# A transformer kernel on eight cores: the first feed-forward's bias moved from GpSimd to TensorE as 32-column matmuls, a third weight buffer, and the second attention's scores from 32-row matmuls

## The chip, the cores and the metric

The kernel runs on one Trainium2 chip, on all eight of its cores (two dies of four). Every core computes 256 of the 2048 output rows; the cores do not talk to each other. The metric is the device time of the slowest core, in microseconds (us), and the median over several runs.

## The reference, cut to what matters

Two batches of 1024 tokens with 256 features go through four residual blocks:

```python
x = x + xattn0(layernorm(x), ctx)     # 8 heads of 64, softmax over 16 keys of the token's own window
x = x + ffn0(layernorm(x))            # 8 groups of 256 tokens, each with its own weights:
                                      #   h1 = xg @ W1[g].T + b1[g];  h2 = h1 @ W2[g].T + b2[g]   (no nonlinearity)
x = x + xattn1(layernorm(x), ctx)     # 16 heads of 16: sigmoid(q k / 4) @ v, 64 keys
x = x + ffn1(layernorm(x))            # slots: softmax(logits), gelu MLP on 1024 slots, combine
```

Since the first feed-forward has no nonlinearity, the kernel multiplies its two matrices first: C[g] = W1[g].T @ W2[g].T (the step `fuse`), and the constant row z[g] = b1[g] @ W2[g].T + b2[g] (the bias of this document) is added to every token.

## The kernel before, in words

A core keeps all 1024 tokens of its batch, in four groups g = 0..3 of 256 tokens, because the last block needs logits over all tokens. Products that must be near float32 are split: every operand x is kept as `x_hi` (a rounded float32, type fp32r) and `x_lo` = x - x_hi, and `split3` (L291 to L293) issues three fp32r matmuls, hi by lo, lo by hi, hi by hi. ScalarE (ACT) writes the hi part out of PSUM and VectorE (DVE) the lo part, so that nearly every PSUM result passes ACT, then DVE, before TensorE (PE) can use it.

For each group the chain is: layer norm (DVE `stats`, `aggr`; GpSimd `rstd`, L443 and L445; DVE `normed`, L704), transpose on PE (`xT`, L927) into one of two PSUM banks taken in turn, the split by ACT and DVE (`xT_out`), then matmuls. The norms are called A (before the first attention), B (before the first feed-forward), C (before the second attention), D (before the last block). `scores`, `probsT`, `attend` are the first attention, `fuse` (L1050, plain float32 matmuls 128x256 on w12r, four parts k of 512 KB per group) and `ffn` the first feed-forward, `query`, `sig`, `val` (L1120), `proj` the second attention, `se` the transposed slot embeddings. From about 129 us on the last block runs, which is not touched.

The order of all steps on every engine is one hand-written list of words, `ORDER`. Each engine walks through it and issues those words that it knows, in that order; engines are strict queues, and semaphores make them wait. `xT.B.1` is PE's part of a step and `xT_out.B.1` what ACT and DVE do with its result.

The bias before: for each group GpSimd (POOL) multiplies the four parts of W2 by b1 (L422), adds the eight pieces (L429 to L437), and, after ACT has written z_hi, subtracts it (L449). `ffn` adds z_hi and z_lo by two matmuls with a matrix of ones (L1067, L1068).

The second attention's scores before: for groups 0 and 1 DMAs on the sync engine's queue stack hi and lo into tiles of 96 rows (`q_stack`, `kw`), so that one matmul (L1105) gives the three products; for groups 2 and 3 keys padded with zeros to 128 rows (`kz_hi`, `kz_lo`, made by POOL, ACT and DVE) take three matmuls per head pair through `split3`. The scores of a group come in four steps sig.g.0 to sig.g.3 on two PSUM banks in turn.

The weights w12r have two buffers: group 2 is loaded into group 0's buffer once `fuse` and the bias's product have read it.

## Time and profile before

| | us |
|---|---|
| median of 3 runs | 232.75 |
| lowest and highest of the three | 231.03, 233.32 |
| the profiled execution's own time | 231.73 |
| its span on the slowest core (core 4) | 229.9 |
| spans of the eight cores | 227.3 to 229.9 |

The profile page gives, for one core, busy time per engine, the span in 40 slices, the chain of waits that ended last, and groups of instructions. PE is the matmul row, PEld its weight loads. A matmul's duration holds its fill and drain; the pace of a stream is the distance between starts. The profiled execution's time lies 1.0 us under the median.

### The profile page before, as it was taken

The page shows a single profiled execution, that of the slowest core. Times are in us where ns is not written, and L with a number is a line of the kernel's source. Part 1 is how long each engine was busy: PE and PEld are TensorE (multiplying, and loading weights), DVE is VectorE, ACT ScalarE, POOL GpSimd, SP SyncE. Part 2 cuts the span into 40 slices and gives each one's busy share as a digit, 9 for nine tenths or more (in the row PEclk, how much of TensorE's full clock was granted, in tenths as well). Part 3 has the DMA queues.
Part 4 walks back from the last instruction along what each step waited for, and adds up shares of the span by engine and source line. Part 5 has one row for each costly group of instructions (what it writes and reads, how often), then busy time and mean ns, then how long its engine had stood idle before and what let it go on. Part 6 is the DMA issues. An engine that isn't in the chain of part 4 may idle for free.

```text
span 229.9 us, 3927 instructions; the slowest of 8 cores (227.3 to 229.9 us)
## 1 busy us (share of the span) xinstructions
PE 210.4 (91%) x1536; PEld 192.0 (83%) x1536; DVE 140.4 (61%) x269; ACT 101.2 (44%) x177; POOL 83.6 (36%) x92
## 2 busy tenths in 40 slices
PE   8559999967959999999889999999999999999995
PEld 8457879855859997887778878999999999999994
DVE  0041368889887969777765545467779456473711
ACT  2000225532343454467544877957746352343310
POOL 3016839898488989445623000000002080000000
PEclk9855589999999999999999999999999999999999
DMA  5999999735000424050013000000000000000001
GB/s 154 283 192 315 350 334 329 259 111 188 18 1 20 102 57 102 0 184 3 0 46 141 0 3 0 0 3 0 0 3 1 0 3 0 3 0 0 4 0 46
DMA packets 7653, 18.71 MB, mean 81 GB/s; under 512 B 1105, under 2 KB 3793, under 8 KB 7250
## 3 DMA queue, kind: packets, MB, share of 16 engines
q1 hardware_dynamic: 7058, 16.75, 23.1%
...
q14 instruction: 7, 0.06, 0.1%
...
## 4 chain that ended last, share of the span: by engine, by line
PE 55%; DVE 22%; ACT 9%; DMA 7%; issue 4%; POOL 2%; SPq 1%; DVEq 0%; ACTq 0%
PE psum L291 13%; PE psum L293 12%; PE psum L292 12%; PE psum L1050 8%; DMA w12r<-in_fw 7%; ACT ef L606 4%; DVE e_lo L670 4%; DVE small L838 3%; DVE lnA L704 2%; PE psum L927 2%; DVE top L873 2%; POOL small L445 2%; DVE lnB L704 2%; PE psum L966 2%; ACT e_hi L509 1%
## 5 line engine op out<-in xcount | busy, mean ns | idle before, releaser
L1050 PE MATMUL psum<-w12r 128*128 128x256 f32 x128 | 33.7, 415 | 3.0 <-DMA w12r<-in_fw 3.0
L1050 PEld LDWEIGHTS psum<-w12r 128*128 128x128 f32 x128 | 25.5, 208 | 7.1 <-DMA w12r<-in_fw 3.1
L479 POOL TENSOR_TENSOR w_lo<-w_f,w_hi 128x512 fp32r<-128x512 f32 x4 | 5.1, 1290 | 51.9 <-ACT w_hi L509 51.9
L291 PE MATMUL psum<-e_lo,xn_hi 128*128 128x256 f32 x64 | 18.4, 287 | 0.0
L291 PE MATMUL psum<-w_lo,h_hi 128*128 128x256 f32 x64 | 18.3, 286 | 0.0
L291 PE MATMUL psum<-slT_lo,w_hi 128*128 128x256 f32 x64 | 18.3, 286 | 0.0
L292 PE MATMUL psum<-slT_hi,w_lo 128*128 128x256 f32 x64 | 18.1, 283 | 0.0
L292 PE MATMUL psum<-e_hi,xn_lo 128*128 128x256 f32 x64 | 18.1, 283 | 0.0
L293 PE MATMUL psum<-slT_hi,w_hi 128*128 128x256 f32 x64 | 18.1, 283 | 0.0
L293 PE MATMUL psum<-w_hi,h_hi 128*128 128x256 f32 x64 | 18.1, 283 | 0.0
L293 PE MATMUL psum<-e_hi,xn_hi 128*128 128x256 f32 x64 | 18.1, 283 | 0.0
L292 PE MATMUL psum<-w_hi,h_lo 128*128 128x256 f32 x64 | 18.1, 283 | 0.0
L422 POOL TENSOR_TENSOR prod<-w12r,pack 128x512 f32<-128x512 f32 x16 | 16.4, 1044 | 3.7 <-DMA w12r<-in_fw 2.9
L680 DVE BATCH_NORM_STATS2 small<-xs 128x6 f32<-128x256 f32 x32 | 11.9, 414 | 7.4 <-DMA xs<-in_x 7.2
L636 ACT ACTIVATE hf<-psum 128x512 f32<-128x512 f32 x16 | 9.6, 598 | 15.2 <-PE psum L293 15.2
L291 PE MATMUL psum<-xTD_lo,se_hi 128*128 128x256 f32 (+1 forms) x44 | 15.3, 349 | 0.1
L293 PE MATMUL psum<-xTD_hi,se_hi 128*128 128x256 f32 (+1 forms) x44 | 14.6, 332 | 0.0
L292 PE MATMUL psum<-xTD_hi,se_lo 128*128 128x256 f32 (+1 forms) x44 | 14.6, 332 | 0.0
L445 POOL TENSOR_TENSOR small<-small 128x2 f32<-128x2 f32 x16 | 11.7, 728 | 6.3 <-DVE small L697 5.3
L861 DVE CAST h_hi<-hf 128x512 fp32r<-128x512 f32 x16 | 7.7, 483 | 10.2 <-ACT hf L636 10.1
L670 DVE TENSOR_TENSOR e_lo<-psum,e_hi 128x1024 fp32r<-128x1024 f32 x8 | 9.6, 1221 | 7.1 <-ACT e_hi L509 7.1
L606 ACT ACTIVATE ef<-psum,small 128x1024 f32<-128x1024 f32 x8 | 8.9, 1116 | 10.3 <-DVE small L838 10.3
...
## 6 DMA issues: line engine op xcount, KB each, us to landing
...
```

The lines of the kernel that those rows point to most:

```text
L291: nc.tensor.matmul(outp, lhs[0], rhs[1], start=start, stop=False, skip_group_check=True)
L292: nc.tensor.matmul(outp, lhs[1], rhs[0], start=False, stop=False, skip_group_check=True)
L293: return nc.tensor.matmul(outp, lhs[0], rhs[0], start=False, stop=stop, skip_group_check=True)
L422: g_.tensor_tensor(pair_of(prod[:, 2 * k * D:2 * (k + 1) * D]), pair_of(w2k), packs["b1"][:, g * OC + 2 * k:g * OC + 2 * k + 2].unsqueeze( ...
L445: g_.tensor_tensor(sc["rs" + ch], sc["ve" + ch], sc["mhalf"][:, 0:2], ALU.pow).then_inc(rs_ready[ch], 1)
L606: a_.activation(ef[m % 3][:, :], pair(("L", m)), ACT.Exp, bias=sc["ncol"][:, m:m + 1], accum_out=sc["zcol"][:, m:m + 1]).then_inc(l_exp, 1)
L636: a_.activation(hf[j % 2][:, :], bank[4 + j % 2], ACT.Gelu).then_inc(g_act, 1)
L670: v_.tensor_tensor(dst, src, f(hi), ALU.subtract).then_inc(done, 1)
L680: v_.bn_stats(sc["bn" + ch][:, 6 * u:6 * u + 6], xs[:, (2 * g + u) * D:(2 * g + u + 1) * D]).then_inc(bn_done[ch], 1)
L704: v_.tensor_scalar(lnx[ch][:, u * D:(u + 1) * D], xs[:, (2 * g + u) * D:(2 * g + u + 1) * D], sc["mv" + ch][:, 2 * u:2 * u + 1], sc["rs" + ...
L861: v_.tensor_copy(h_hi[j][:, :], hf[j % 2][:, :]).then_inc(g_hi, 1)
L1050: last = mm(bank[5][:, m * D:(m + 1) * D], w12r[g % 2][:, w1c + m * P:w1c + (m + 1) * P], w12r[g % 2][:, w2c:w2c + D], start=c == 0 and m ...
```

## The change

1. The bias goes to PE as a pseudo-norm called Z. `b1z` is a tile of zeros with b1 in every 32nd column (POOL clears it, one DVE copy fills it at the start). `xT.Z.g` issues eight float32 matmuls with 32 weight columns (L872 in the new kernel), four to each of two rounds over the four 32-row strips of a PSUM bank, and one (L874) that adds b2. They take a turn in the two banks of the transposes. `xT_out.Z.g` is a 128x256 copy to z_hi on ACT and a subtraction to z_lo on DVE. POOL's products, sums and z_lo are gone.
2. The scores of the second attention are computed straight from q_hi, q_lo, kc_hi, kc_lo: for each 32-row strip three fp32r matmuls (L1042 in the new kernel), with neighbours in the stream on different strips and different banks. A group has two steps, sig.g.0 and sig.g.1, of 12 matmuls each, which fill both banks. The stacking DMAs, the padded keys and their copies are gone. `val` now waits for all four sigmoids of its group.
3. w12r gets a third buffer, so that group 2's weights wait for nothing and group 3's wait for group 0.
4. The sync engine's loads became words of `ORDER`, in the order they had. A few waits were added (`normed` on the last transposes, `xT_out` on the last reader of its tile). Otherwise `ORDER` is kept, with `xT.Z.g` after `fuse.g.3` and `xT_out.Z.g` near it.

```diff
-STACKED = 2
 WPARTS = 4
+WBUFS = 3
...
-bias.0.3 bias_sum.0.0 bias_sum.0.1 stats.A.2 xT.A.1 fuse.0.3 aggr.A.2 stats.A.3 softmax.0 softmax_sum.0 xT_out.A.1 softmax_rec.0
...
+scores_max.0 fuse.0.2 ld_w.2.2 scores_out.0 stats.A.2 xT.A.1 fuse.0.3 xT.Z.0 xT_out.A.1 ld_w.2.3 aggr.A.2 stats.A.3 softmax.0
+softmax_sum.0 xT_out.Z.0 softmax_rec.0 heads_v_lo rstd.A.2 l1_keys softmax_out.0 probsT.0 csplit.0 scores.1 probsT_out.0 wqo
...
+softmax_sum.2 attend.1 fuse.1.3 xT.Z.1 xT_out.B.0 ld_w.3.3 xT_out.Z.1 attend_out.1 stats.B.1 wqo_lo se_scale xT.A.3
...
+rstd.B.2 fuse.2.3 xT.Z.2 xT_out.Z.2 se_out.2 normed.C.1 xT.C.1 normed.B.2 attend.3 xT_out.C.1 se.3 attend_out.3 xT.B.2 query.1
...
+xT_out.C.2 val.0.1 fuse.3.3 xT.Z.3 xT_out.Z.3 xT.B.3 sig_out.1.0 val_out.0.1 xT_out.B.3 proj.0 proj_out.0 csplit.3 query.2
...
-        w12r = [place(f"w12r{i}", 2 * OC * D, 77 + 16 * i) for i in range(2)]
-        prod = place("prod", OC * D, 117)
+        w12r = [place(f"w12r{i}", 2 * OC * D, kb) for i, kb in enumerate((77, 93, 145)[:WBUFS])]
+        b1z = place("b1z", GROUPS * OC * PC, 117)
...
-                if g >= 2:
-                    sp.wait_ge(w_used, 4 * (g - 2) + k + 1)
-                    sp.wait_ge(z_prod, 4 * (g - 2) + k + 1)
-                sp.dma_start(w12r[g % 2][:, part], fw[g, k]).then_inc(in_w[g % 2][k], 16)
+                if g >= WBUFS:
+                    sp.wait_ge(w_used, 4 * (g - WBUFS) + k + 1)
+                    sp.wait_ge(xT_psum, XT_TURN["Z", g - WBUFS] + 1)
+                sp.dma_start(w12r[g % WBUFS][:, part], fw[g, k]).then_inc(in_w[g % WBUFS][k], 16)
...
-            def bias(g, k):
-
-                w2k = w12r[g % 2][:, (4 * k + 2) * D:(4 * k + 4) * D]
-                pool.wait_ge(in_pack, 16)
-                pool.wait_ge(in_w[g % 2][k], 16 * (g // 2 + 1))
-                if k == 0 and g >= 1:
-                    pool.wait_ge(z_step, 4 * g)
-                pair_of = lambda t: t.rearrange("p (c n) -> p c n", c=2)
-                g_.tensor_tensor(pair_of(prod[:, 2 * k * D:2 * (k + 1) * D]), pair_of(w2k), packs["b1"][:, g * OC + 2 * k:g * OC + 2 * k + 2].unsqueeze(2).to_broadcast([P, 2, D]),
-                                 ALU.mult).then_inc(z_prod, 1)
-
-            def bias_sum(g, i):
-
-                if i == 0:
-                    pool.wait_ge(z_prod, 4 * g + 4)
-                    g_.tensor_tensor(prod[:, 0:4 * D], prod[:, 0:4 * D], prod[:, 4 * D:8 * D], ALU.add).then_inc(z_step, 1)
-                    return
-                pool.wait_ge(z_step, 4 * g + 1)
-                g_.tensor_tensor(prod[:, 0:2 * D], prod[:, 0:2 * D], prod[:, 2 * D:4 * D], ALU.add).then_inc(z_step, 1)
-                pool.wait_ge(z_step, 4 * g + 2)
-                g_.tensor_tensor(prod[:, 0:D], prod[:, 0:D], prod[:, D:2 * D], ALU.add).then_inc(z_step, 1)
-                pool.wait_ge(z_step, 4 * g + 3)
-                pool.wait_ge(in_b2, 16)
-                g_.tensor_tensor(z[g % 2][:, :], prod[:, 0:D], z0[:, g * D:(g + 1) * D], ALU.add).then_inc(z_step, 1)
+            g_.memset(b1z[:, :], 0.0).then_inc(consts, 1)
...
                 act.wait_ge(xT_psum, XT_TURN[ch, g] + 1)
+                if ch == "Z":
+                    if g >= 2:
+                        act.wait_ge(b_out, g - 1)
+                    copy(z_hi[g % 2][:, :], xT_bank(ch, g)[:, 0:D], xT_hid)
+                    return
+                if ch != "D" and g >= 1:
+                    act.wait_ge(xT_used[ch], g)
...
+                if g >= 1:
+                    dve.wait_ge(xT_psum, XT_TURN[ch, g - 1] + 1)
...
+                if ch == "Z":
+                    low(z_lo[g % 2][:, :], xT_bank(ch, g)[:, 0:D], z_hi[g % 2][:, :], xT_lod)
+                    return
...
+            def bias():
+                dve.wait_ge(consts, 5)
+                v_.tensor_copy(b1z[:, :].rearrange("p (c n) -> p c n", n=PC)[:, :, 0], packs["b1"]).then_inc(b1z_ready, 1)
...
+            def bias(g, n):
+
+                pe_.wait_ge(xT_lod, n - 1)
+                if g == 0:
+                    pe_.wait_ge(b1z_ready, 1)
+                    pe_.wait_ge(in_b2, 16)
+                for k in range(WPARTS):
+                    pe_.wait_ge(in_w[g % WBUFS][k], 16 * (g // WBUFS + 1))
+                for c in range(OC):
+                    rows, w2c = slice(PC * (c % 4), PC * (c % 4 + 1)), (4 * (c // 2) + 2 + c % 2) * D
+                    mm(xT_bank("Z", g)[rows, 0:D], b1z[:, (g * OC + c) * PC:(g * OC + c + 1) * PC], w12r[g % WBUFS][:, w2c:w2c + D],
+                       start=c < 4, stop=4 < c, skip_group_check=True)
+                mm(xT_bank("Z", g)[0:PC, 0:D], ident[:, 0:PC], z0[:, g * D:(g + 1) * D], start=False, stop=True, skip_group_check=True).then_inc(xT_psum, 1)
...
-            def sig_(g, j):
-
-                n = 4 * g + j
-                if g >= STACKED:
-                    pe_.wait_ge(q_lod, g + 1)
-                    pe_.wait_ge(kz_done, 8)
-                elif j < 2:
-                    pe_.wait_ge(q_in[g % 2][j], 6 * 16 * (g // 2 + 1))
-                if n == 0:
-                    pe_.wait_ge(kw_in, 12 * 16)
+            def sig_(g, half):
+
+                pe_.wait_ge(q_lod, g + 1)
+                if g == 0 and half == 0:
+                    pe_.wait_ge(kc_lod, 1)
                     pe_.wait_ge(x_ready["B"], GROUPS)
-                elif n == 1:
                     pe_.wait_ge(se_lod, 4)
                 else:
-                    pe_.wait_ge(s_sig, n - 1)
-                for i in range(2):
-                    m = 2 * j + i
-                    if g >= STACKED:
-                        last = split3(bank[6 + j % 2][:, i * GT:(i + 1) * GT], both(kz_hi, kz_lo, m * P, P),
-                                      both(q_hi[g % 2], q_lo[g % 2], m // 4 * GT, GT), True, True)
-                        continue
-                    last = mm(bank[6 + j % 2][:, i * GT:(i + 1) * GT], kw[0:3 * PC, m * P:(m + 1) * P],
-                              q_stack[g % 2][0:3 * PC, m * GT:(m + 1) * GT], start=True, stop=True, skip_group_check=True)
-                last.then_inc(s_psum, 1)
...
-                pe_.wait_ge(s_sig, 4 * g + 2 * ct + 2)
+                pe_.wait_ge(s_sig, 4 * g + 4)
```

What this does to the queues, at two places. First DVE and ACT at the end of the third `fuse`, where C.1 is the next layer norm that PE waits for. DVE before:

```order
L680 BN_STATS small<-xs 128x6 x2
L670 TENSOR_TENSOR pT_lo<-psum,pT_hi 128x256
L688 BN_AGGR small<-small 128x2 x4
L816 SCALAR_TENSOR_TENSOR se_lo<-psum,small,se_hi 128x512
L704 TENSOR_SCALAR lnC<-xs,small 128x256 x2
L704 TENSOR_SCALAR lnB<-xs,small 128x256 x2
```

and in the changed kernel:

```order
L604 BN_STATS small<-xs 128x6 x2
L594 TENSOR_TENSOR pT_lo<-psum,pT_hi 128x256
L612 BN_AGGR small<-small 128x2 x4
L594 TENSOR_TENSOR z_lo_76<-psum,z_hi_74 128x256
L749 SCALAR_TENSOR_TENSOR se_lo<-psum,small,se_hi 128x512
L630 TENSOR_SCALAR lnC<-xs,small 128x256 x2
L630 TENSOR_SCALAR lnB<-xs,small 128x256 x2
```

The copy z_lo now stands ahead of se_lo and of lnC, which used to follow each other directly. ACT at the same place before:

```order
L509 ACTIVATE q_hi_93<-psum 128x512
L509 ACTIVATE pT_hi<-psum 128x256
L569 ACTIVATE se_hi<-psum,small 128x512
L509 ACTIVATE xT_hiC<-psum 128x512
L509 ACTIVATE c_hi_68<-psum 128x512
```

and in the changed kernel:

```order
L438 ACTIVATE q_hi_89<-psum 128x512
L438 ACTIVATE pT_hi<-psum 128x256
L438 ACTIVATE z_hi_74<-psum 128x256
L503 ACTIVATE se_hi<-psum,small 128x512
L438 ACTIVATE xT_hiC<-psum 128x512
L438 ACTIVATE c_hi_69<-psum 128x512
```

z_hi now stands ahead of se_hi; it reads PSUM that PE fills behind the 12 matmuls of `fuse`. PE there before:

```order
L1050 MATMUL psum<-w12r_65 128x256 x12
L927 MATMUL psum<-pack,lnC 128x128 x4
```

and in the changed kernel, with the nine new matmuls between `fuse` and the transposes of C.1:

```order
L995 MATMUL psum<-w12r_67 128x256 x12
L872 MATMUL psum<-w12r_67,b1z 32x256 x8
L874 MATMUL psum<-z_73,pack 32x256
L858 MATMUL psum<-pack,lnC 128x128 x4
```

The second place is ACT after the last part of the last `fuse`, before (o_hi is the attention output that `proj.0` on PE waits for):

```order
L509 ACTIVATE xT_hiC<-psum 128x512
L592 ACTIVATE sig_89<-psum 128x512
L509 ACTIVATE o_hi<-psum 128x512
L509 ACTIVATE xT_hiB<-psum 128x512
L509 ACTIVATE c_hi_69<-psum 128x512
L509 ACTIVATE z_hi_76<-z_74 128x256
```

and in the changed kernel:

```order
L438 ACTIVATE xT_hiC<-psum 128x512
L438 ACTIVATE z_hi_75<-psum 128x256
L516 ACTIVATE sig_85<-psum 128x512
L438 ACTIVATE o_hi<-psum 128x512
L438 ACTIVATE xT_hiB<-psum 128x512
L438 ACTIVATE c_hi_70<-psum 128x512
```

z_hi has moved from behind c_hi to ahead of the sigmoid and of o_hi.

## Rows read from the trace of the kernel before

**Rows 1.** The page of core 4: engines' busy time, granted clock and DMA share in 40 slices.

```profile
PE 210.4 (91%) x1536; PEld 192.0 (83%) x1536; DVE 140.4 (61%) x269; ACT 101.2 (44%) x177; POOL 83.6 (36%) x92
...
PEclk9855589999999999999999999999999999999999
DMA  5999999735000424050013000000000000000001
```

**Rows 2.** Waits of PE: line, releaser, us in total, times, longest.

```profile
PE psum L1050 <- DMA w12r<-in_fw: 3.0, 1, 3.0
PE psum L1029 <- DVE probs L779: 2.0, 1, 2.0
PE psum L927 <- DVE lnC L704: 1.9, 1, 1.9
...
PE psum L927 <- DVE lnA L704: 1.2, 1, 1.2
```

**Rows 3.** PE by stretches: bounds, length, busy (instructions), granted clock, DMA share, GB/s.

```profile
60.00:70.00 10.00, 7.09 (x53) 1.00 0.01 2
70.00:80.00 10.00, 10.00 (x66) 1.00 0.27 65
```

**Rows 4.** Timeline of DVE: start, length, line, operation, shapes, idle before.

```profile
45.78 2.30 DVE L779 TENSOR_TENSOR probs<-probs,small 128x256 f32<-128x256 f32 x1
...
48.61 0.72 DVE L704 TENSOR_SCALAR lnB<-xs,small 128x256 f32<-128x256 f32 x2
...
51.13 3.16 DVE L704 TENSOR_SCALAR lnA<-xs,small 128x256 f32<-128x256 f32 x2
...
62.62 2.15 DVE L704 TENSOR_SCALAR lnC<-xs,small 128x256 f32<-128x256 f32 x2 [0.28 <-POOL small L445]
```

**Rows 5.** Timeline of POOL, the instructions beside those of rows 4.

```profile
45.21 2.59 POOL L475 TENSOR_TENSOR wqo_lo<-wqo_f,wqo_hi 128x1024 fp32r<-128x1024 f32 x1
...
50.35 3.79 POOL L462 TENSOR_TENSOR slot_s<-slot_s,small 128x1024 f32<-128x1024 f32 x2
...
62.56 1.26 POOL L432 TENSOR_TENSOR prod<-prod 128x512 f32<-128x512 f32 x1
```

**Rows 6.** Two lines of PE by source: durations, first and last start in us, forms.

```profile
L939 PE MATMUL psum<-hcT,wv0s x16: 420/422/475, 11.1 to 14.4; 128*128 128x64 f32 x16
...
L966 PE MATMUL psum<-kT,wq0s x32: 417/417/473, 21.5 to 24.7; 64*128 64x64 f32 x32
```

**Rows 7.** Timeline of PE at the places of the change; columns as in rows 4.

```profile
44.26 1.89 PE L1050 MATMUL psum<-w12r 128*128 128x256 f32 x8
...
76.63 0.60 PE L927 MATMUL psum<-pack,lnC 128*128 128x128 f32 x4
...
92.32 0.66 PE L927 MATMUL psum<-pack,lnB 128*128 128x128 f32 x4
93.52 0.38 PE L291 MATMUL psum<-wqo_lo,o_hi 128*128 128x256 f32 x1 [0.54 <-DVE o_lo L670]
93.74 0.28 PE L292 MATMUL psum<-wqo_hi,o_lo 128*128 128x256 f32 x1
93.86 0.28 PE L293 MATMUL psum<-wqo_hi,o_hi 128*128 128x256 f32 x1
...
107.34 1.07 PE L1120 MATMUL psum<-sig,vc 128*32 128x256 f32 x16
```

**Rows 8.** Timelines of ACT (two rows) and DVE: copies like those in the new chains.

```profile
66.01 0.68 ACT L569 ACTIVATE se_hi<-psum,small 128x512 fp32r<-128x512 f32 x1
66.58 0.42 ACT L509 ACTIVATE z_hi<-z 128x256 fp32r<-128x256 f32 x1
...
73.86 0.72 DVE L816 SCALAR_TENSOR_TENSOR se_lo<-psum,small,se_hi 128x512 fp32r<-128x512 f32 x1
```

**Rows 9.** PE of core 3 by stretches; columns as in rows 3.

```profile
61.50:63.00 1.50, 1.07 (x7) 0.77 0.00 0
63.00:64.50 1.50, 0.94 (x4) 0.50 0.02 5
```

More of the change, by code:

```diff
@@ L55 @@
-scores_max.1 scores_out.1 fuse.1.1 attend_out.0 softmax.1 xT.A.2 aggr.A.3 bias.1.0 bias.1.1 bias.1.2 bias.1.3 stats.B.0 aggr.B.0
-squares.0 softmax_sum.1 l1_keys_out softmax_rec.1 softmax_out.1 xT_out.A.2 fuse.1.2 squares.1 probsT.1 scores.2 rstd.A.3 rstd.B.0
-normed.B.0 probsT_out.1 xT.B.0 scores_max.2 scores_out.2 softmax.2 normed.A.3 softmax_sum.2 attend.1 fuse.1.3 xT_out.B.0
-attend_out.1 stats.B.1 wqo_lo se_scale xT.A.3 softmax_rec.2 xT_out.A.3 ffn.0 aggr.B.1 bias_sum.1.0 rstd.B.1 l1_values ffn_out.0
@@ L59 @@
-scores.3 csplit.1 softmax_out.2 stats.C.0 probsT.2 l1_values_out probsT_out.2 fuse.2.0 scores_max.3 se.0 aggr.C.0 scores_out.3
-softmax.3 normed.B.1 attend.2 rstd.C.0 normed.C.0 softmax_sum.3 xT.C.0 softmax_rec.3 attend_out.2 xT_out.C.0 softmax_out.3 se_out.0
-bias_sum.1.1 bias.2.0 xT.B.1 query.0 probsT.3 zsplit.1 xT_out.B.1 se.1 bias.2.1 se_out.1 stats.B.2 bias.2.2 ffn.1 ffn_out.1 se.2
-query_out.0 bias.2.3 bias_sum.2.0 stats.C.1 probsT_out.3 fuse.2.1 fuse.2.2 aggr.C.1 rstd.C.1 aggr.B.2 rstd.B.2 fuse.2.3 se_out.2
@@ L75 @@
[L75 to L77 removed]
+ld_pack ld_q0 ld_x.0 ld_w.0.0 ld_x.1 ld_w.0.1 ld_w.0.2 ld_w.0.3 ld_x.2 ld_x.3 ld_b2 ld_kv1 ld_w.1.0 ld_w.1.1 ld_w.1.2 ld_w.1.3
@@ new lines @@
+stats.B.0 aggr.B.0 squares.0 softmax_sum.1 l1_keys_out softmax_rec.1 softmax_out.1 xT_out.A.2 fuse.1.2 ld_w.3.2 squares.1
+probsT.1 scores.2 rstd.A.3 rstd.B.0 normed.B.0 probsT_out.1 xT.B.0 scores_max.2 scores_out.2 softmax.2 normed.A.3
+softmax_sum.2 attend.1 fuse.1.3 xT.Z.1 xT_out.B.0 ld_w.3.3 xT_out.Z.1 attend_out.1 stats.B.1 wqo_lo se_scale xT.A.3
+softmax_rec.2 xT_out.A.3 ffn.0 aggr.B.1 rstd.B.1 l1_values ffn_out.0 scores.3 csplit.1 softmax_out.2 stats.C.0 probsT.2
+l1_values_out probsT_out.2 fuse.2.0 scores_max.3 se.0 aggr.C.0 scores_out.3 softmax.3 normed.B.1 attend.2 rstd.C.0 normed.C.0
@@ L136, in build @@
         z0 = place("z0", GROUPS * D, 133)
-        z = [place(f"z{i}", D, 199 + i) for i in range(2)]
         z_hi = [place(f"z_hi{i}", D, 201 + i, F32R) for i in range(2)]
@@ L147, in build @@
         wqo_f = place("wqo_f", 2 * KT * D, 113)
-        kw = place("kw", PAIRS * P, 141, F32R)
-        q_stack = [place(f"q_stack{i}", PAIRS * GT, 145 + 8 * i, F32R) for i in range(2)]
         vc = place("vc", PAIRS * PC, 161)
@@ L1049, in fuse @@
                     for m in range(KT):
-                        last = mm(bank[5][:, m * D:(m + 1) * D], w12r[g % 2][:, w1c + m * P:w1c + (m + 1) * P],
-                                  w12r[g % 2][:, w2c:w2c + D], start=c == 0 and m == 0, stop=c == OC - 1 and m == KT - 1,
+                        last = mm(bank[5][:, m * D:(m + 1) * D], w12r[g % WBUFS][:, w1c + m * P:w1c + (m + 1) * P],
+                                  w12r[g % WBUFS][:, w2c:w2c + D], start=c == 0 and m == 0, stop=c == OC - 1 and m == KT - 1,
                                   skip_group_check=True)
```

187 lines of the change are left out of this document (74 added, 113 removed).

## The prediction

> **What bounds the kernel now.** I read the page of the slowest core first: TensorE (PE) is busy 210.4 of 229.9 us, and no other engine comes near [rows 1]. The work after about 129 us is not touched; what counts is the stretch from 31 us, where PE's clock is back at full speed [rows 1], to 129 us. There PE is not the only limit. The waits show it standing for DVE: 2.0 us for the softmax result, 1.9 us for lnC, 1.2 us for lnA [rows 2]. By stretches, 60 to 70 us has 7.09 us of busy PE, 70 to 80 us has all 10 [rows 3]. So a gain on DVE's side pays up to about 67 us, PE work put in after it costs its full length, and a new wait there costs its full length too.
>
> Why DVE is late is seen when its rows are laid beside POOL's. A norm of two 128x256 rows takes 0.72 us at 48.61; the same takes 3.16 us at 51.13 and 2.15 us at 62.62, and a product that should be short takes 2.30 us at 45.78 [rows 4]. Each long one overlaps a POOL instruction and ends with it: wqo_lo from 45.21 for 2.59 us, the scaling of slot_s from 50.35 for 3.79 us, a bias sum from 62.56 for 1.26 us with its successors [rows 5]. Only the last belongs to the bias. The first two stay in POOL's queue at the same place, so the change lifts only one of the three blocks that PE waits for.
>
> **The third buffer: zero.** The only wait of PE for w12r is 3.0 us, for the very first part [rows 2], whose place in the queue is the same. Group 2's weights now move somewhat earlier behind everything that is needed first; the engines are full to about 40 us either way [rows 1].
>
> **The bias on TensorE.** A group gets 8 matmuls with 32 weight columns, so 16 records, since a float32 matmul leaves two, and one more matmul of two records on strip 0. The nearest row has that shape: 16 records of `val` take 1.07 us with their tail [rows 7], and a 128-column float32 stream has a pace of just under 1.89/8 = 0.24 us a record, tail included, by the row at 44.26 [rows 7]; I use 0.22. On strip 0 stand three matmuls in a row, 6 x 0.22 = 1.3 us. I take **1.35 us a group**. The ends: 1.07 us when all overlaps, and 18 x 0.22 = 4.0 us when the strips don't run side by side, which the row of `val` speaks against. The removed DVE, ACT and POOL work has no direct term.
>
> What it costs on the path depends on what stands behind it, group by group.
>
> *Z.0.* The softmax's reciprocal and product on DVE now stand behind z_lo, which waits for PE, then for z_hi on ACT (0.42 us [rows 8]). With z_lo and the product at about 0.4 us each and the reciprocal shorter, PE stands some 0.9 us before `probsT.0` and is 1.35 + 0.9 = 2.3 us late. Behind it PE stood 2.0 us anyway for the softmax of group 1 [rows 2]. wqo_lo still blocks that product, and both move together with DVE's chain, about 0.7 us later: of the delay some 1.5 us is taken up by this wait, +0.75 us is left. *Z.1* falls into the 1.2 us wait for lnA [rows 2]. The transposes A.3 must now also wait for B.0's low part, their bank's neighbour in the new sequence: +0.3 us. Sum so far **+1.05 us**.
>
> *lnC at 62.62.* With the sums gone it takes 0.72 us [rows 4]. DVE reaches it 0.7 us later than before, at 63.3, and PE gets its transposes at 64.1 instead of 64.8. From 1.05 us late PE is 0.7 us early: **-1.75 us**.
>
> *Z.2, the largest term.* Before, the transposes C.1 follow `fuse` at 76.63 without a wait [rows 7], as lnC had been made while PE multiplied. Now z_lo stands ahead of se_lo and lnC in DVE's queue, and z_hi ahead of se_hi in ACT's, and both wait for the last new matmul. PE has nothing between. The chain after PE's end: about 0.25 us of drain and semaphore, z_hi until 0.6 us, se_hi for 0.68 us [rows 8] until 1.25 us, se_lo for 0.72 us [rows 8] until 2.0 us, lnC for 0.72 us [rows 4]: 2.7 us in which PE stands. With the matmuls, **+4.05 us**.
>
> *Z.3.* The same at the fourth group. Before, `proj.0` starts at 93.52, 1.2 us after the transposes at 92.32 [rows 7]. Now o_hi is behind z_hi and a sigmoid: 0.25 us, then 0.3, 0.5 and 0.6 us on ACT, 0.65 us on DVE, with the hand-overs 2.4 us after the new matmuls. 1.35 + 2.4 - 1.2 = **+2.55 us**.
>
> **The 32-row matmuls.** A split matmul has a pace of 0.12 us (93.74, 93.86) [rows 7]. What two on different row strips do is shown by the start of the kernel, both at half clock. 16 records with 128 rows have starts over 14.4 - 11.1 = 3.3 us, 0.22 us each; 32 records with 64 rows, on alternating halves, need 24.7 - 21.5 = 3.2 us, 0.103 us each [rows 6]. So they overlap in pairs, weight loads included, and I take 24 x 0.06 = 1.44 us a group. Groups 0 and 1 had 8 x 0.12 = 0.96 us: **+1.0 us** for both. Group 2 had 24 x 0.12 = 2.88 us, so -1.45 us, but its second half now waits until both sigmoids of the first are done, some 0.85 us beyond the `val` that stands between: **-0.6 us**. Group 3 hangs on the sigmoids, the second of which waits for a norm; behind them now stand 12 matmuls and two sigmoids instead of 6 matmuls and one: **+0.6 us**. The stacking DMAs had landed before they were needed; their removal is worth nothing.
>
> The Trainium skill (TensorE: Matmul & The Clock Gate, LDWEIGHTS) says that a 32x128 weight load takes as long as a 128x128 one, since only the columns count. Read as a serial price of the loads, that would make the 32-row form no cheaper than the padded one, and the sum that of the third rival below.
>
> **The clock.** Core 4 has full clock throughout this stretch; core 3, which also stands for lnC at about 60 to 62 us, falls to 0.50 in the next slices (0.77, then 0.50) [rows 9], which is 1.2 of 2.4 GHz. New waits of 2.7 and 1.9 us will do that to some cores, and the removed one spares some. I put **+0.6 us** on it for the slowest core.
>
> **Sum.** 1.05 - 1.75 + 4.05 + 2.55 + 1.0 - 0.6 + 0.6 + 0.6 = +7.5 us on the profiled execution's 231.73 us: **239.2 us**. That execution lies 1.0 us under the median of the runs shown, 232.75 us, so against the median this is 2.8%. About 1% of 232.75, or 2.3 us, is what a measurement of this kernel can tell from no change.
>
> **Rivals.**
> - *The new chains are covered* (0.12). If ACT and DVE get through them while PE still works, 2.7 us, the 1.2 us that Z.3's wait adds and the clock's 0.6 us go: 234.7 us, within 1%. For it: DVE has much less to do and is not slowed. Against it: both queues are strict, and the transposes C.1 follow the new matmuls directly.
> - *POOL's relief outweighs the matmuls* (0.09, faster). The mechanism is the blocked DVE between 45 and 66 us. If DVE runs ahead there so far that wqo_lo and the scaling of slot_s miss its products, the waits of 2.0 and 1.2 us go [rows 2] and the 2.9 us that PE lacks from 60 to 70 us [rows 3]; DVE and ACT then reach the fourth group early too, which takes 0.8 us from the distance before `proj.0` and the waits for sigmoids from the scores (+1.0 - 1.45 - 1.45 = -1.9 us). 231.7 - 6.1 - 0.8 + 5.4 - 1.9 = 228.3 us. It decides if PE stands less than about 0.5 us between Z.2 and C.1. Against it: those two POOL steps are released by the same DVE and ACT steps as before, so they move with the blocked ones.
> - *The 32-row matmuls don't overlap* (0.06). At the full-clock half of 0.22 us, 0.11 us each, a group takes 2.64 us, 1.2 us more, for three groups on the path and half of that for the fourth: +4.2 us, 243.4 us.
> - *The clock falls in both new waits on the slowest core* (0.10). A fall of some 4 to 7 us costs half its length: +2 to 3.5 us, each time: 242 to 245 us.
>
> **Numbers.** The forecast has 0.63, and its own range is 236.5 to 241.5 us (bias matmuls of 1.07 to 1.7 us a group, chains 0.5 us shorter or longer). To hold 8 in 10 the range goes into the covered case and into the clock's: **234.2 to 243.5 us**. Faster by over 1% 0.09; within 1% 0.12; slower by over 1% 0.79, the forecast with the last two rivals.
>
> **What would show it.** Right: in the stretch of Z.2 a wait of PE at its transposes of C.1 for lnC of 2.5 us or more, with z_hi, se_hi, se_lo, lnC in a chain; a wait for o_lo of nearly 2 us at `proj.0`; 8 matmuls of the bias in about 1.1 us; scores with starts 0.06 us apart; lnC, once the third `fuse` nears, at 0.72 us; the two long DVE rows beside wqo_lo and slot_s still there. Wrong: no wait of PE behind Z.2, or scores 0.11 us apart, or DVE's long rows gone altogether, or a first 31 us that differ by more than a microsecond.

## The result and the profile after

The changed kernel takes 243.52 us in the median of 4 runs (240.85 to 245.88), the kernel before in the same comparison 232.33 us (231.03 to 233.32). The ratio is 1.045, with a 95% interval of 1.034 to 1.056: slower by 4.5%, where the forecast was 7.5 us or 3.2% on the profiled execution (239.2 us for 231.73); the median lies at the upper end of its range, 243.5. The profiled execution took 240.85 us, its slowest core, core 1, has a span of 239.0 us: 9.1 us more than core 4 of before. Some executions of any of these kernels are slow (one die visibly longer at a lower clock, or over 1.5% above the kernel's fastest): ratios here and below leave them out, medians in us include them, so that the 4.5% is 10.4 us where the medians are 11.2 us apart.

The page of core 1, the lines that answer to [rows 1]:

```profile
PE 216.2 (90%) x1640; PEld 193.0 (81%) x1640; DVE 133.9 (56%) x270; ACT 99.0 (41%) x173; POOL 42.8 (18%) x55
...
PEclk9755999999999799999979999999999999999999
DMA  6999999910000000004004000000000000000001
```

POOL is at half its busy time (42.8 for 83.6 us), and the time did not fall with it. PE has 5.8 us more of busy time and 3.3 us more of idle time. The granted clock dips in two places after the start, the slices that begin at 78 and 120 us; on the slowest core of before it does not.

PE's waits on core 1, to be laid beside [rows 2] (line, releaser, us in total, times, longest):

```profile
PE psum L858 <- DVE lnC L630: 3.0, 2, 2.5
PE psum L1042 <- ACT sig L516: 2.8, 2, 1.4
...
PE psum L285 <- DVE o_lo L594: 2.2, 3, 1.6
PE psum L1058 <- ACT sig L516: 1.1, 1, 1.1
PE psum L858 <- DVE xT_loB L594: 1.1, 1, 1.1
```

The old waits for the softmax and for lnC have shrunk to 0.4 and 0.5 us; new are one for lnC in another place, one for o_lo, two for sigmoids at the scores, one for sigmoids at `val` and one for xT_loB. The one for lnC is Z.2. PE, ACT and DVE there (start, length, line, operation, shapes, idle before and its releaser):

```profile
73.15 1.07 PE L872 MATMUL psum<-w12r,b1z 128*32 128x256 f32 x16
74.03 0.59 PE L874 MATMUL psum<-z,pack 128*32 128x256 f32 x2
...
77.11 0.94 PE L858 MATMUL psum<-pack,lnC 128*128 128x128 f32 x4 [2.48 <-DVE lnC L630]
```

```profile
74.67 0.38 ACT L438 ACTIVATE z_hi<-psum 128x256 fp32r<-128x256 f32 x1 [7.43 <-PE psum L874]
74.95 0.68 ACT L503 ACTIVATE se_hi<-psum,small 128x512 fp32r<-128x512 f32 x1
```

```profile
75.08 0.42 DVE L594 TENSOR_TENSOR z_lo<-psum,z_hi 128x256 fp32r<-128x256 f32 x1 [4.71 <-ACT z_hi L438]
75.66 0.75 DVE L749 SCALAR_TENSOR_TENSOR se_lo<-psum,small,se_hi 128x512 fp32r<-128x512 f32 x1 [0.15 <-ACT se_hi L503]
76.33 0.73 DVE L630 TENSOR_SCALAR lnC<-xs,small 128x256 f32<-128x256 f32 x2
```

This is the predicted chain link by link: z_hi behind the last bias matmul, se_hi, se_lo, lnC, then the transposes at 77.11. DVE had been idle for 4.71 us, waiting for Z.2 with lnC ready to be made behind it. Z.3 is of the same kind. PE, then ACT and DVE:

```profile
96.18 1.07 PE L872 MATMUL psum<-w12r,b1z 128*32 128x256 f32 x16
...
97.59 0.66 PE L858 MATMUL psum<-pack,lnB 128*128 128x128 f32 x4
99.84 0.38 PE L285 MATMUL psum<-wqo_lo,o_hi 128*128 128x256 f32 x1 [1.59 <-DVE o_lo L594]
```

```profile
97.70 0.39 ACT L438 ACTIVATE z_hi<-psum 128x256 fp32r<-128x256 f32 x1 [4.21 <-PE psum L874]
97.98 0.59 ACT L516 ACTIVATE sig<-psum 128x512 f32<-128x512 f32 x1
98.46 0.60 ACT L438 ACTIVATE o_hi<-psum 128x512 fp32r<-128x512 f32 x1
...
99.09 0.69 DVE L594 TENSOR_TENSOR o_lo<-psum,o_hi 128x512 fp32r<-128x512 f32 x1 [0.55 <-ACT o_hi L438]
```

DVE beside POOL, which answers to [rows 4] and [rows 5]. First DVE, then POOL:

```profile
42.98 2.30 DVE L712 TENSOR_TENSOR probs<-probs,small 128x256 f32<-128x256 f32 x1
...
48.33 3.53 DVE L630 TENSOR_SCALAR lnA<-xs,small 128x256 f32<-128x256 f32 x2
...
60.47 0.73 DVE L630 TENSOR_SCALAR lnC<-xs,small 128x256 f32<-128x256 f32 x2 [0.28 <-POOL small L384]
```

```profile
42.40 2.60 POOL L410 TENSOR_TENSOR wqo_lo<-wqo_f,wqo_hi 128x1024 fp32r<-128x1024 f32 x1
...
47.91 3.80 POOL L397 TENSOR_TENSOR slot_s<-slot_s,small 128x1024 f32<-128x1024 f32 x2
```

The two long DVE rows stand where they stood, since wqo_lo and slot_s moved with them; only lnC has its 0.73 us back (2.15 before). The Trainium skill (SBUF — State Buffer, two separate sides) says that DVE and GpSimd share a pair of ports that one of them holds for its whole instruction while the other is fully blocked. The ends of these rows agree: 42.98 + 2.30 lies 0.28 us behind the end of wqo_lo, 48.33 + 3.53 lies 0.15 us behind that of slot_s.

**Where the time went.** Starts of PE's rows cut the kernel into pieces. A column gives the time from the landmark before it up to its own: the first `fuse`, fuse.2.0 (the first part of group 2), the transposes xT.C.0, fuse.2.1, the transposes xT.C.1, the first scores sig.0.0, and T.0, the first transposes of weights in the last block. The first two pieces differ from core to core by some us. Behind fuse.2.0 they repeat to some 0.02 us, except where a core's clock falls. Medians of the 8 cores of each profiled execution, in us:

```
                    first fuse  ..fuse.2.0  ..xT.C.0  ..fuse.2.1  ..xT.C.1  ..sig.0.0  ..T.0   ..end
before                  16.4       41.1       4.97       8.16       5.18       3.71     49.1    100.6
after                   16.3       39.5       3.55       6.61       9.24       5.09     55.8    100.9
e1 Z later              16.6       38.9       3.55       6.61       6.69       4.01     56.1    100.9
e2 bias only            16.3       39.8       3.55       6.61       9.24       5.04     51.6    100.6
e3 scores only          16.5       41.8       4.97       8.14       5.18       4.12     52.9    100.6
e5 bias, Z later        16.0       39.0       3.55       6.61       6.69       3.60     49.8    100.6
e6 waits filled         16.3       39.7       3.55       6.62       9.24       4.02     56.6    100.9
e7 e3, by strip         16.2       40.1       4.97       8.04       5.18       4.11     56.7    100.6
e8 Z.2 later            16.3       39.5       3.55       6.61       6.69       4.02     56.3    100.9
e9 e1 + score banks     16.1       38.8       3.55       6.61       6.69       4.02     53.3    100.9
```

And from sig.0.0 on, one core each (start of the step, counted from the start of sig.0.0; T.0 agrees on all 8 cores of before to 0.04 us, of e5 to 0.02):

```
                    val.0.0  val.0.1  proj.0  proj.1  proj.2  proj.3   T.0
before                8.16     9.56    13.18   23.97   30.03   36.52   49.06
after (core 1)        9.30    11.37    17.52   28.80   34.65   43.29   55.83
e3 (core 2)           9.32    11.38    14.13   25.39   32.56   40.35   52.90
e1 (core 4)           9.29    11.36    15.68   27.08   34.14   41.92   56.10
e5                    8.16     9.56    13.88   24.65   30.72   37.20   49.76
e9 (core 0)           9.29    11.35    15.67   26.84   32.57   39.11   51.65
```

### The profile page after: what moved, and what is told of

Read it like the earlier page. It is cut to its first block, busy times and chain, and to the rows that moved or that the text cites. A ratio compares the mean times of both kernels' runs of the same rounds, so it can differ in the third digit from the quotient of the medians.

```text
span 239.0 us, 4062 instructions; the slowest of 8 cores (234.7 to 239.0 us)
## 1 busy us (share of the span) xinstructions
PE 216.2 (90%) x1640; PEld 193.0 (81%) x1640; DVE 133.9 (56%) x270; ACT 99.0 (41%) x173; POOL 42.8 (18%) x55
## 4 chain that ended last, share of the span: by engine, by line
PE 58%; DVE 19%; ACT 9%; DMA 7%; issue 4%; POOL 1%; SPq 1%; DVEq 0%; ACTq 0%
PE psum L285 12%; PE psum L287 11%; PE psum L286 11%; PE psum L995 9%; DMA w12r<-in_fw 7%; ACT ef L530 4%; DVE e_lo L594 3%; DVE small L766 3%; PE psum L1042 3%; PE psum L858 3%; PE psum L1058 2%; DVE lnA L630 2%; DVE top L801 2%; PE psum L872 1%; ACT e_hi L438 1%
## 5 line engine op out<-in xcount | busy, mean ns | idle before, releaser
L995 PE MATMUL psum<-w12r 128*128 128x256 f32 x128 | 32.1, 400 | 2.8 <-DMA w12r<-in_fw 2.8
L995 PEld LDWEIGHTS psum<-w12r 128*128 128x128 f32 x128 | 24.4, 199 | 6.7 <-DMA w12r<-in_fw 2.9
L516 ACT ACTIVATE sig<-psum 128x512 f32<-128x512 f32 x16 | 9.2, 598 | 14.2 <-PE psum L1042 11.4
L382 POOL TENSOR_SCALAR small<-small 128x2 f32<-128x2 f32 x12 | 2.7, 226 | 59.1 <-DVE small L612 59.1
## 6 DMA issues: line engine op xcount, KB each, us to landing
wv0s<-in_wv ACTq DMA_DIRECT2D x1, 512.0 KB, 10.4
```

The lines of the kernel that those rows point to most:

```text
L516: a_.activation(sig[j][:, :], bank[6 + j % 2], ACT.Sigmoid, scale=DH1 ** -0.5).then_inc(s_sig, 1)
L995: last = mm(bank[5][:, m * D:(m + 1) * D], w12r[g % WBUFS][:, w1c + m * P:w1c + (m + 1) * P], w12r[g % WBUFS][:, w2c:w2c + D], start=c == ...
```

## The experiments

All in the order in which they were run. Ratios are to the kernel before in the same comparison.

**e1, the whole change with the Z steps of ACT and DVE later.** PE's order is untouched; three words move:

```diff
- softmax_sum.0 xT_out.Z.0 ... probsT_out.0
+ softmax_sum.0 ... probsT_out.0 xT_out.Z.0
- xT.Z.2 xT_out.Z.2 se_out.2 normed.C.1 xT.C.1 normed.B.2
+ xT.Z.2 se_out.2 normed.C.1 xT.C.1 normed.B.2 xT_out.Z.2
- xT.Z.3 xT_out.Z.3 xT.B.3 sig_out.1.0 val_out.0.1
+ xT.Z.3 xT.B.3 sig_out.1.0 val_out.0.1 xT_out.Z.3
```

> Three words of ORDER moved, nothing else: the copies z_hi and z_lo of group 0 stand behind those of probsT.0, group 2's behind lnB.2 (and so behind se_lo and lnC.1), group 3's behind the attention output o. Queue theory (PE stands for lnC after Z.2 and for o_lo after Z.3 only because ACT and DVE have z ahead of them): the waits of 2.5 us for lnC and 1.6 us for o_lo nearly vanish, Z.0's 0.5 us too, and with fewer falls of the clock the time drops by 4 to 6 us, to about 238.5. Rival, PE's own work is what costs (nine new matmuls and 24 score matmuls a group): the waits go but PE stands later for the same things, under 1.5 us gained, 242 or more.

Measured: 237.05 us (236.54 to 237.2), ratio 1.016 [1.013, 1.019]. The wait of 2.5 us for lnC is gone, the piece up to xT.C.1 is 6.69 instead of 9.24 us. 5.18 + 1.41 us of bias matmuls would be 6.59, so nearly nothing is left but the matmuls. Of the 4.5% the order of two strict queues made 2.9. On the median core of the profiled executions, which a single late core does not move, it is a little under half: before 229.0, e1 233.7, after 237.8 us.

**e2, the bias on TensorE alone, e3, the new scores alone.** Each is the kernel before with one half of the change, two weight buffers in both.

> The bias on TensorE alone, at the places that it has in the changed kernel; two weight buffers and the scores as before. If the two parts simply add, and the bias with its queue positions is the larger: 238.5 to 240 (+6 to +8 over before), with the waits for lnC of 2.5 and for o_lo of 1.6 us in place. If instead the 32-row scores are the main cost: under 236.

> The second attention's scores by 32-row matmuls alone, the bias on GpSimd and two weight buffers as before. Mode-switch and sigmoid theory (each half costs some 0.3 us beside its 12 x 0.06 us, and the second half waits for two sigmoids that start together): 235.5 to 236.5 (+3 to +4). My prediction's terms for it summed to +1.0, which would be 233.3. If both parts share a cost (GpSimd's relief is missing here), it could exceed the rest: over 237.

Measured: e2 240.56 us, 1.029 [1.021, 1.037]; e3 237.34 us, 1.016 [1.012, 1.020]. 2.9 and 1.6% make 4.5%, which is the whole. The halves do not help each other. On the median core they add up too, but the scores are the larger half: e2 is 3.8 us longer than before (232.8 for 229.0), e3 4.8 (233.8), after 8.8. What e2 loses beyond that is its slowest cores, 1 and 3 (236.2 and 235.4 us), whose clock came back late at the start, of which e5 tells more. e3 lies where e1 lies: what is left of the loss once the order is mended is the scores.

**e4, the whole change with two weight buffers.**

```diff
-WBUFS = 3
+WBUFS = 2
```

> The changed kernel with two weight buffers instead of three. Theory of the prediction, the third buffer is worth nothing: 243.5, the same within 1%. Rival, the earlier loads disturb the start or help fuse.2: a difference of 1 us or more either way, seen as a wait of PE for w12r at fuse.2 or fuse.3 here.

Measured: 243.21 us, 1.040 [1.031, 1.048], against 1.045 [1.034, 1.056] with three: the third buffer makes no difference that can be told, as predicted. The wait for w12r at fuse.2 or fuse.3 that the rival needs is on no core: PE waits for w12r once on each, for the first part.

**e5, the bias alone with Z later (e2 with e1's moves).**

> Kernel before with the bias on TensorE only (two buffers, the old scores), and the vector engines' Z steps behind probsT_out.0, normed.B.2 and val_out.0.1 as in e1. Theory (the bias costs its 1.4 us of matmuls a group, nearly paid for by the relief of the layer norms, and all that it lost beside was Z.2's and Z.3's place in the order): e2's 240.6 less the 6.5 us that e1 took off the whole change, so 234.1 (233.2 to 235.2), a ratio of 1.000 to 1.009. Rival (the 36 matmuls and their clock are the loss, the queues only a part of it): 237 or more. A second rival: without the new scores there is more cover for the waits, and it comes out under the kernel before, 231.5.

Measured: 231.33 us (229.95 to 233.08, 10 runs), 0.999 [0.994, 1.003]. Lower than the theory's range; the second rival was nearest. Without the new scores, Z.3's move pays too: sig.0.0 to T.0 is 49.8 us, against 51.6 in e2. The median core is 226.1 us long, 2.9 us less than in before, and yet the time is the same. Why is seen at the start, by stretches (bounds, length, busy, granted clock, DMA share, GB/s), first core 4, then core 7:

```profile
20.00:25.00 5.00, 5.00 (x49) 0.88 0.98 329
25.00:30.00 5.00, 5.00 (x54) 1.00 1.00 348
```

```profile
20.00:25.00 5.00, 5.00 (x33) 0.50 0.97 340
25.00:30.00 5.00, 5.00 (x44) 0.68 0.99 343
```

On cores 1 and 7 the clock stays at 0.50, which is 1.2 of 2.4 GHz, until 28 us, on the others until about 20 us. From the first to the last fuse of group 0 these two need 17.6 and 17.8 us, the rest 13.1 to 14.1. They are the two slowest cores (229.2 and 229.0 us), and the slowest is the time.

**e6, the whole change with the new waits filled.**

```diff
+ def fill(g, n, count):
+     pe_.wait_ge(q_lod, n)
+     for _ in range(count):
+         mm(bank[2][:, 0:GT], wqo_hi[:, 0:P], wqo_hi[:, 0:GT], start=True, stop=True, ...)
  bias(g, n)
+ if g == 2: fill(g, 1, 18)
  ...                                   # proj
+ if g == 0: fill(g, 2, 10)
  pe_.wait_ge(o_lod, g + 1)
```

> The whole change, with matmuls that nobody reads put into the two new waits: 18 of 128x128 by 256 columns behind Z.2 (2.1 us of its 2.5) and 10 behind xT.B.3 (1.2 of 1.6). Theory (a wait of over 2 us is paid twice, since the granted clock falls and the 5 us behind it run slow): xT.C.1 to sig.0.0 goes back from 5.2 us to about 3.8, and the kernel from 243.5 to about 241.5 (240.5 to 242.5). Rival (the wait alone is the price, and the slower stretch is other work): 243.5 or, with what the extra matmuls overrun, up to 244.5.

PE on core 1 of e6:

```profile
73.26 1.07 PE L874 MATMUL psum<-w12r,b1z 128*32 128x256 f32 x16
...
74.67 2.40 PE L1021 MATMUL psum<-wqo_hi 128*128 128x256 f32 x18
77.22 0.66 PE L860 MATMUL psum<-pack,lnC 128*128 128x128 f32 x4 [0.15 <-DVE lnC L630]
```

The step from xT.C.1 to sig.0.0 is 4.02 us on all 8 cores, where after had 4.0 on three cores and 5.0 to 5.2 on five. So this wait cost a second time, 1 to 1.2 us by the clock, on five of eight cores. But the whole is not faster: 244.96 us, 1.052 [1.046, 1.058]; the theory's 241.5 is a miss. The median core is as long as in after (237.7 for 237.8 us), and the slowest, core 6, has the late clock at the start again. Core 5 by stretches, in after and in e6:

```profile
75.00:80.00 5.00, 4.90 (x29) 0.66 0.02 3
...
105.00:110.00 5.00, 3.64 (x41) 0.93 0.57 213
110.00:115.00 5.00, 4.73 (x37) 0.73 0.00 0
```

```profile
75.00:80.00 5.00, 4.85 (x40) 1.00 0.01 3
...
105.00:110.00 5.00, 3.64 (x33) 0.73 0.62 213
110.00:115.00 5.00, 5.00 (x29) 0.59 0.00 0
```

What was saved at 75 us came back at 105 to 115 us on this core, where the sigmoid waits stand: sig.0.0 to T.0 takes 57.2 to 57.9 us on four cores of e6 and 55.8 on the other four; in after it is 55.8 on five. With two of the waits filled, the clock fell at a later one on half of the cores.

**e7, e3 with the scores sorted by strip.**

```diff
- for ct in range(KT):
-     for n, (keys, q) in enumerate(...):
-         for i in range(2):
+ for i in range(2):
+     for ct in range(KT):
+         for n, (keys, q) in enumerate(...):
```

> e3 (the new scores alone) with the 12 matmuls of a half sorted by strip: six on one strip of 32 rows, then six on the next. Theory (two neighbouring matmuls on different strips run beside each other, .06 us each): now one after the other, .11 to .12 us each, .65 us more in each of 8 halves, of which the first sigmoid's earlier start gives back a part in the groups that wait for sigmoids: 237.3 + 3.5, 240.8 (239 to 242.5). Rival (the pace of .06 is that of a short matmul whatever strip it is on): 237.3, or less by the earlier sigmoid, 236.5.

Measured: 240.69 us, 1.041 [1.036, 1.045], against e3's 1.016: 5.6 us at 232 us, in the theory's direction. Its size within a half was not as expected. Core 1 of e7:

```profile
79.58 0.35 PE L1045 MATMUL psum<-q_lo,kc_hi 32*128 32x256 f32 x1 [0.25 <-DVE se_lo L769]
...
79.91 0.38 PE L1045 MATMUL psum<-q_lo,kc_hi 32*128 32x256 f32 x2
...
80.81 1.99 PE L998 MATMUL psum<-w12r 128*128 128x256 f32 x8
```

A half takes 80.81 - 79.58 = 1.23 us, 0.32 more than the 0.91 of the alternating order, not 0.65: the second strip's matmuls begin at 79.91, three places before the first strip's are through. 8 times 0.32 is 2.6 us; from sig.0.0 to T.0 the median core lost 3.8 (56.7 for 52.9). The rest is not located; the clock is the candidate (core 7 of e7, its slowest, has a mean clock of 0.915).

**e8, the whole change with Z.2's copies alone moved.**

> The whole change with Z.2's copies alone moved behind normed.B.2. Theory: Z.2 holds the larger part of e1's 6.5 us, its wait of 2.5 us and the clock that falls behind it (5.2 against 3.7 us up to sig.0.0): 243.5 - 4 = 239.5 (238.5 to 240.5). Rival (Z.3 and Z.0, or a wait that only moves on to Z.3, hold as much): 241.3 or more.

Measured: 240.24 us, 1.037 [1.033, 1.040]. By the ratio, 2 us, which is nearer the rival; the 240.24 us lie in the theory's range. By the pieces, 9.24 to 6.69 and 5.09 to 4.02, 3.6 us: the theory. The median core says the same (233.6 for 237.8 us). Cores 4 and 7 of e8 are the slowest, and they have the late clock: 17.5 us from the first to the last fuse of group 0, the others 13.3 to 14.1. A step's price is read from the pieces; the total also draws a start.

**e9, e1 with the second halves of groups 2 and 3 in banks 4 and 5.**

```diff
+ def sig_bank(g, half):
+     return 4 if g >= 2 and half == 1 else 6
- pe_.wait_ge(s_sig, 4 * g + 2 * half)
+ pe_.wait_ge(s_sig, 4 * g)          # for these halves; and c_lod, x_ready["C"] at GROUPS
- mm(bank[6 + i]...
+ mm(bank[sig_bank(g, half) + i]...
```

> e1 (the whole change with Z later), with the second half's scores of groups 2 and 3 in banks 4 and 5, so that they need not wait until the first half's sums are read. Theory (of the 3.4 us that the scores cost beyond their matmuls, most is PE standing for sigmoids, 2.8 us in two waits, because a half of two strips holds both banks): both waits go, and of each about 1.2 us stays gained (the half's 0.9 us and the hand-over leave the chain of sigmoids): a ratio of 1.006 to 1.010 in place of e1's 1.016. Rival (ScalarE's four sigmoids in a row are the bound, and the wait only moves on to val): e1's 1.016, with the wait of val for sig at 2 us or more.

Measured: 236.12 us, 1.015 [1.008, 1.023]; the interval is wide, and the total settles nothing. The pieces do: both waits of PE at the scores for sigmoids are gone, and sig.0.0 to T.0 falls from 56.1 to 53.3 us, where the theory had 2.4 us. The wait of val for the last sigmoids stayed, at 1.43 us for 1.14 in e1 (core 2):

```profile
115.41 1.07 PE L1065 MATMUL psum<-sig,vc 128*32 128x256 f32 x16 [1.43 <-ACT sig L519]
```

Core 0 of e9 kept its full clock from 80 us on, and lets the 6.34 us by which T.0 is later on core 4 of e1 than in e5 be split. Against e5, core 0 of e9 is 1.79 us late at proj.0 and 1.89 at T.0: this is the scores' own work. Against it, core 4 of e1 loses 0.24 us up to proj.1, 2.57 from there to proj.3 (14.84 for 12.27), where the two sigmoid waits stand, and 1.64 behind proj.3 (14.18 for 12.54), where only its lower clock differs (0.81 from 120 to 130 us in e1, 1.00 in e9).

**e10, one full-array matmul in the middle of every half of scores.**

```diff
  for ct in range(KT):
+     if ct == 1:
+         mm(bank[6][:, 0:GT], zz[:, :], wqo_hi[:, 0:GT], start=False, stop=True, ...)   # zz is zero
```

> The whole change with one more matmul of 128x128 by 256 columns (zero weights, so that it adds nothing) in the middle of each half of scores, between its two groups of columns. Theory (going between strips of 32 rows and the full array costs some 0.17 us each time, as the starts of after suggest: 24 matmuls in pairs at 0.12 us are 1.44 us, the distance from sig.0.0 to val.0.0 grew by 1.14 where 0.48 was due): a half of group 0 takes 0.12 + 2 x 0.17 us more, 1.35 to 1.4 us in place of 0.91. Rival (no switching cost, the rest is the waiting for a bank): 0.12 us more, 1.03.

The half in after (core 1), and then in e10 (core 1):

```profile
82.32 0.39 PE L1042 MATMUL psum<-q_lo,kc_hi 32*128 32x256 f32 x2
82.55 0.28 PE L1042 MATMUL psum<-q_hi,kc_lo 32*128 32x256 f32 x2
82.67 0.28 PE L1042 MATMUL psum<-q_hi,kc_hi 32*128 32x256 f32 x2
...
83.23 1.13 PE L995 MATMUL psum<-w12r 128*128 128x256 f32 x4
```

```profile
80.62 0.39 PE L1048 MATMUL psum<-q_lo,kc_hi 32*128 32x256 f32 x2
...
80.96 0.27 PE L1048 MATMUL psum<-q_hi,kc_hi 32*128 32x256 f32 x2
81.17 0.39 PE L1044 MATMUL psum<-wqo_hi,zz 128*128 128x256 f32 x1
81.48 0.38 PE L1048 MATMUL psum<-q_lo,kc_hi 32*128 32x256 f32 x2
...
82.03 1.13 PE L999 MATMUL psum<-w12r 128*128 128x256 f32 x4
```

The pairs stand 0.12 us apart, as predicted. The half has grown from 0.91 to 82.03 - 80.62 = 1.41 us, by 0.50: 0.12 for the matmul and 0.19 for each of two switches. The first pair of strips after a full matmul stands 0.23 us from its successor, the full one 0.21 us behind the last pair and 0.31 before the next. This is the theory's size, and over the rival's 0.12 us. The added matmul writes a bank that the strips write too; that this makes the gap is unlikely, as the same 0.21 us stand in after between the last pair (83.02) and `fuse` (83.23), which writes another bank. The one execution of e10 took 250.72 us, and sig.0.0 to T.0 60.5 to 63.2 us on its cores, for 55.8 to 57.2 in after: more than the 8 x 0.50 us of the halves, and the rest is not located. The Trainium skill (TensorEngine Tiling (Array Packing), Tiling Modes) says that changing the tiling mode drains TensorE; these rows agree and give the price here, some 0.17 to 0.19 us a switch, 0.7 us a group with its two halves.

**e11, e5 with more warm-up matmuls at the start.**

```diff
-WARM_UP = 12
+WARM_UP = 22
  ...                                   # fuse, ahead of its first wait for weights
+ if g == 0 and k == 0:
+     for _ in range(12):
+         mm(bank[7][:, 0:P], ones[:, :], ones[:, :], start=True, stop=True, ...)
```

> e5 (bias on TensorE, Z later, the old scores) with 10 more warm-up matmuls ahead of the first keys and 12 behind the first values, where PE waits for its inputs at half clock. Theory (the slowest core is the one whose clock comes back last: first fuse to fourth takes 13.1 to 14.1 us on six cores of e5 and 17.6 to 17.8 us on the two slowest, cores 1 and 7): if all cores get it back by about 20 us, the slowest is near the median core, 226 to 228 us, a ratio of 0.975 to 0.985. Rival (the clock does not care for these, or the matmuls only delay the first fuse, and the weights' arrival bounds the start): 231 to 233 us, no gain.

Measured: 229.18 us (the runs compared 227.3 to 229.7), 0.984 [0.978, 0.989]: 1.6% under the kernel before, beyond the interval, and the fastest of all here. Core 7 now:

```profile
20.00:25.00 5.00, 5.00 (x49) 1.00 0.94 288
25.00:30.00 5.00, 5.00 (x54) 1.00 1.00 370
```

First to last fuse of group 0 takes 11.6 to 12.9 us on all cores. The median core is no shorter than in e5 (226.4 for 226.1 us), since the first fuse starts 2 us later, behind the extra matmuls; it is the two late cores that are gone.

**e12, the kernel before with e11's warm start alone.**

> The kernel before with e11's 22 more matmuls at the start alone, the bias on POOL. In the trace of before the cores whose clock came back late (0, 3, 4; first to fourth fuse 17.5 to 17.8 us) lose nothing behind the wait for the softmax, and those where it came back early (5, 6, 7; 13.7 to 14.5 us) fall to half clock there and lose 2.3 us and mostly 1.5 us more. Theory: an early clock is given back in these waits as long as the long waits stand, so the warm start alone gives little, a ratio of 0.99 to 1.00, and e11's gain needs both parts. Rival: the warm start is all of e11's gain, 0.98 to 0.985.

Measured: 231.99 us (10 runs), 0.997 [0.992, 1.002]: no change, the theory. Group 0 takes 11.6 to 11.8 us on all cores, but now the clock falls on every core somewhere between 30 and 50 us (core 6):

```profile
35.00:40.00 5.00, 5.00 (x23) 0.50 0.98 344
40.00:45.00 5.00, 5.00 (x23) 0.86 0.76 256
```

So neither part alone shortens the time, which is that of the slowest core (0.997 and 0.999), and both together do (0.984). Why is seen behind group 0, from its last fuse to fuse.2.0. In before the cores with a late clock (0, 1, 3, 4) take 23.5 to 24.4 us there and the others, whose clock falls behind the wait for the softmax (0.50 to 0.52 from 45 to 50 us), 26.2 to 27.7: early and late cores end nearly alike. In e12 all start early and take 24.0 to 28.7. In e5, where the wait for the softmax is 0.7 us and the clock 1.00 on all cores from 30 to 60 us, all eight take 25.0, and nothing evens out a late start. The median core gains the same by the warm start in either kernel, 0.7 us over the executions that the ratios use; what e11 removes is the distance from it to the slowest core, 3.4 us in e5 and 1.1 in e11, against 2.5 in before and 2.2 in e12.

## Why the prediction was right or wrong

Core 1 of after against core 4 of before, the two slowest, piece by piece. The pieces come to 9.1 us, the difference of the spans.

*Third buffer, 0 predicted.* No effect seen (e4).

*Z.0 and Z.1, +1.05.* Measured +1.4 from group 0's last fuse to fuse.2.0 (25.7 us for 24.3). PE is delayed by 1.4 + 0.52 us at Z.0 and its wait for the softmax shrinks from 2.0 to 0.4 us; at Z.1 the transposes A.3 wait 1.1 us for xT_loB, the neighbour in the new sequence of banks, where they waited as long for lnA. Half of it is order again: e1, with Z.0's copies later, takes 25.0 us here.

*lnC, -1.75.* Measured -1.4, for the reason given. Six of before's eight cores, though not core 4, also lost time to the clock behind this wait (8.15 on four, 9.0 on two, for 6.61 us), which the change gave back to them. The forecast rested on core 4, so it missed that nothing hangs on this core alone.

*Z.2, +4.05.* Measured +4.06 (9.24 for 5.18), and e1 took 2.55 of it away. 18 records of the bias take 1.41 us, 1.35 predicted.

*Z.3, +2.55.* Measured +2.53 from val.0.1 to proj.0 (6.15 for 3.62). In the full change this wait was not had back by e1: proj.0 comes 1.8 us earlier and T.0 does not (56.10 for 55.83). The two sigmoid waits are the same in both (1.36 and 1.46 us); the clock behind them took it (core 4 of e1: 0.57 from 103 to 107 us, 0.81 from 120 to 130). Without the new scores it can be had (e2, 51.6, to e5, 49.8).

*Scores, +1.0 for groups 0 and 1, -0.6 and +0.6 for the others.* This step failed, in its size. The pace of 0.06 us was right (e7, e10), 24 of them are 1.44 us a group. What the sum left out is the switch between strips and full array, four a group, and the new place of a wait. The steps of the groups interleave, so the cost is read by pieces and not by group:

- Up to sig.0.0: +0.3 us (4.02 us at full clock in e6, 3.72 before; 4.12 for 3.71 in e3). 0.25 us of it is a wait for se_lo, which the old kernel placed at sig.0.1.
- sig.0.0 to val.0.1 holds group 0 and sig.1.0, 36 strip matmuls for 10 stacked ones: +1.8 us, where the prediction's paces give 36 x 0.06 - 10 x 0.12 = 0.96.
- proj.0 to proj.1 holds the rest of group 1 and all of group 2, 36 strip matmuls for 30: +0.5 us. By the paces 1.4 us should have been saved; six switches and a wait of 1.36 us for sigmoids, priced at 0.85, have eaten it.
- proj.1 to proj.2 holds half of group 3: -0.2 us.
- proj.2 to proj.3 holds the other half: +2.15 us, of which 0.86 is the clock (8.64 against 7.79 us on core 2 of e3, which has its full clock there) and 1.3 what hangs on the second wait (e9, without it, has 6.54 where before has 6.49).

The two waits at the scores (109.38 and 120.11), in after:

```profile
109.38 0.38 PE L1042 MATMUL psum<-q_lo,kc_hi 32*128 32x256 f32 x2 [1.36 <-ACT sig L516]
...
120.11 0.38 PE L1042 MATMUL psum<-q_lo,kc_hi 32*128 32x256 f32 x2 [1.45 <-ACT sig L516]
```

The prediction saw the mechanism (a half holds two banks, and the next must wait until both are read) and priced it at 0.85 and 0.6 us. Together the scores came to +3.7 where 1.0 stood. The rival that denied the overlap is refuted by the starts, and with it the serial reading of the Trainium skill's rule on weight loads: whatever a load takes by itself, loads on different strips run beside each other.

*The clock, +0.6.* Failed in size too: 1.2 us behind Z.2 (5.21 us from xT.C.1 to sig.0.0, 4.02 with the wait filled, e6) and 0.86 in group 3, +2.1 together. The mechanism of the fourth rival is thus real, with smaller falls than its 2 to 3.5 us each; the 4 to 7 us that it gave a fall stand in no row of before.

*What no term named: the start.* From 0 to the last fuse of group 0, core 1 of after is 3.6 us earlier than core 4 of before (18.0 + 13.9 against 17.8 + 17.8 us), because core 4's clock came back late. Nothing in the change does that: e4 and e5 have two such late cores each. The prediction had named a first 31 us that differ by more than a microsecond as a sign of being wrong, and the sign came. Without it the pieces of this pair would be +12.7 us. It hid the misses above in the profiled execution: that 240.85 us lie so near the forecast's 239.2 is luck. By the ratio, 10.4 us, they are seen. The last 0.3 us are behind T.0, and their cause was not looked for.

Misses in sum: scores +2.7, clock +1.5, Z.0/Z.1 and lnC +0.7, the piece behind T.0 +0.3, start -3.6, which with 7.5 gives 9.1 us. The direction and the two largest terms, with their chains of waits, held. The forecast's own range of 236.5 to 241.5 held the profiled execution and not the median. Its 2.8% set a forecast for the profiled execution against the median of the old kernel; like with like it was 3.2%, and 4.5% was measured.
